# Unused matmuls in the pauses of the batch norms, and ahead of the last sums but one of each round

## The chip, the cores and the metric

The kernel runs on one core of one Trainium2 chip. The metric is the device time of one execution in microseconds (us). A core has TensorE (PE, matrix products), VectorE (DVE), ScalarE (ACT), GpSimd (POOL) and DMA queues; each engine works through its own instructions in order and waits on semaphores for the others. TensorE's clock is granted at one of two levels: a share of 1.00 in the profile is 2.4 GHz, 0.50 is 1.2 GHz.

## The reference

A graph of 3125 nodes with 64 features and 50000 edges, sorted by destination. Four networks follow one another, each added to its input and layer-normalised. Cut to what matters:

```python
x = _layernorm(x + gat(x))        # 3 layers of graph attention, 8 heads
x = _layernorm(x + rgcn(x))       # 2 layers, one 64x64 weight for each of 65 relations
x = _layernorm(x + gin(x))        # (1 + eps) * x + segment_sum(x[src], dst)
x = _layernorm(x + weighted(x))   # the one below

agg = segment_sum(h[src] * edge_weight[:, None], dst)
x = agg + h
x = relu(bn(x @ W1 + b1, gamma1, beta1))
x = relu(bn(x @ W2 + b2, gamma2, beta2))
# bn: gamma * (x - mean over nodes) * rsqrt(variance over nodes + 1e-5) + beta
```

## The kernel before

Nodes lie in 25 tiles of 128, edges in chunks of at most 128 that share one node tile. There are 416 steps of one chunk each; 8 steps are a half, so that a round over the edges has `HV` = 52 halves, numbered 0 to 51. GpSimd gathers the source rows of each chunk from a table in DRAM (indirect DMA, lines 650 and 668) and TensorE adds them to the sums of their nodes: for every step one matmul of a one-hot matrix (128 edges x 128 nodes, made by VectorE, lines 1562 and 1564) with the gathered rows, into the PSUM place of that tile (`add`, line 1216).

There are three rounds for the attention layers and then four of this kind, written in `add_gathered` and `add_mixed`: first relational, second relational, plain (`gin`) and weighted (`wgin`). Only 49 of the 52 halves have gathered rows to wait for (`LOADS` = 49); the last three sum what is there already. So the last four sums, halves 48 to 51, stand behind the last gathered row one after the other. The order on TensorE is the order in which the code is written. A half first loads its eight places into registers and then waits for its one-hots. In the first relational round TensorE also looks up edge counts for the next half (line 1205) ahead of each sum.

`keep_busy(n)` (line 980) issues n matmuls of the identity with a constant, 512 columns wide in bf16, into PSUM bank 7. Nobody reads their result and they wait for nothing. Before, 16 stand ahead of half 48, 3 ahead of half 51, 10 ahead of the first projection of the batch norms and 16 ahead of the second, there behind the turn of the scales.

After the weighted round come the two batch norms (`l` = 0 and 1). Each projects the nodes (`project`: turns on TensorE, line 959, copied to `xT` by ScalarE, multiplied with the weights, line 969, biased into `w1` by VectorE), sums the columns over all nodes (`add_columns`, line 1314, a matmul with ones; a long one for each eight tiles and a short one for the last), lets VectorE subtract the mean and ScalarE square, and sums the squares the same way. VectorE makes the scale of each feature; for `l` = 1 TensorE turns it into a column (line 1325), which ScalarE applies in the second projection.

Of the kernel before, what the change touches and what calls it, by code (L numbers as in the profile page):

```python
# [129 lines left out]
def build(nc, a, out):  # L130
    with ExitStack() as ctx:
# [176 lines left out]
        def counts_ps(g):  # L308

            return ps[:, 5 + g, 0:4 * REL].rearrange("p (s c) -> p s c", c=REL)  # L310
# [11 lines left out]
        HV = 2 * ITERS  # L322
# [181 lines left out]
        def _(sp):  # L504
# [23 lines left out]
            for l, (pj, _) in tuple(enumerate(gats))[1:]:  # L528
                sp.dma_start(wn[:, l, 0:D], a[f"L0_gnn_W{l + 1}"]).then_inc(pj.w.sem, 16)
                for k, n in enumerate((f"L0_gnn_a_src{l + 1}", f"L0_gnn_a_dst{l + 1}")):  # L530
                    broad(att[:, l, k, :], a[n].rearrange("h c -> (h c)"), pj.w)
                broad(gat_bias[:, l, :], a[f"L0_gnn_b{l + 1}"], pj.w)
# [3 lines left out]
            for l, (ex, _) in enumerate(rels):  # L536
                broad(rel_bias[:, l, 0, :], a["L1_gnn_bias"][l], ex.vec)
                broad(rel_bias[:, l, 1, :], a["L1_gnn_res_b"][l], ex.vec)
# [408 lines left out]
        def _(pe):  # L947
# [29 lines left out]
            def keep_busy(n, bank=7):  # L977

                for _ in range(n):
                    pe.matmul(ps[:, bank, :], ident_h[:], busy_rhs, start=True, stop=True, skip_group_check=True)  # L980
# [7 lines left out]
            def clear_sums():  # L988
                for b in range(BANKS):
                    pe.matmul(ps[:, b, :], ident_h[0:1, :], nothing[0:1, 0:1].broadcast_to([1, 512]), start=True, stop=False, skip_group_check=True)  # L990

            def places(i, q):

                return nc.values_load_multi_w_load_instructions(
                    place[0:1, bass.ds(i * (2 * HALF) + q * HALF, HALF)], engines=(mybir.EngineType.PE,),
                    min_val=0, max_val=(BANKS - 1) * 512 + (PERBANK - 1) * PITCH,
                    skip_runtime_bounds_check_because="a step's tile is a count of TILES - 1 comparisons, "
                                                      "so its place is one of the TILES places")[1]

            def slots(half):  # L1000

                return nc.values_load_multi_w_load_instructions(
                    place[0:1, bass.ds(half * HALF + STEPS, HALF)], engines=(mybir.EngineType.PE,),
                    min_val=0, max_val=(SLOTS - 1) * D,
                    skip_runtime_bounds_check_because="a step's slot is its chunk's number modulo SLOTS, times D")[1]
# [186 lines left out]
            def add_gathered(r, before):  # L1192
                before.acc_read.wait(pe, 1)
                clear_sums()

                counting = r.kind == "rel" and r.layer == 0

                def look(half, q):
                    to = places(0, half)
                    r.turned.wait(pe, half + 1)  # L1200
                    if not (isinstance(half, int) and half == 0):
                        pe.wait_ge(rel_taken, half * 2)
                    for k in range(HALF):
                        for m in range(2):
                            ins = pe.matmul(counts_ps(k // 4)[:, k % 4, :], onehot_T[:, q, k, :], nodeq[:, 1 + m, bass.ds(to[k], REL)],  # L1205
                                            start=m == 0, stop=m == 1, skip_group_check=True)
                    ins.then_inc(rel_looked, 1)

                def add(half, q, part, landed):
                    to = places(0, half)  # L1210
                    row = slots(half)
                    r.hot.wait(pe, half + 1)
                    if landed is not None:
                        r.gathered[part].wait(pe, landed)
                    for k in range(HALF):
                        ins = pe.matmul(flat[:, bass.ds(to[k], D)], onehot[:, q, k, :], rows_flat[:, bass.ds(row[k], D)],  # L1216
                                        start=False, stop=False, skip_group_check=True)
                    ins.then_inc(r.summed.sem, 1)
                if r.mixed:
                    add_mixed(r, add)  # L1220
                    return
                if counting:
                    look(0, 0)
                with pe.Fori(0, LOADS // PARTS) as i:
                    for b in range(PARTS):
                        if counting:
                            look(i * PARTS + (b + 1), (b + 1) % 2)
                        add(i * PARTS + b, b % 2, b, i * (16 * HALF) + 16 * HALF)
                for half in range(LOADS - 1, HV):
                    if counting and half + 1 < HV:  # L1230
                        look(half + 1, (half + 1) % 2)
                    if half == LOADS - 1:
                        keep_busy(16)
                    if half == HV - 1:
                        keep_busy(3)
                    add(half, half % 2, 0, 16 * HALF * (LOADS // PARTS) + 16 * SHORT if half == LOADS - 1 else None)

            def add_mixed(r, add):

                def units(g, a, q):  # L1240
                    for t in range(UNITS[q], UNITS[q + 1]):
                        r.tile_hot.wait(pe, g * TILES + (t + 1 - TILES))
                        if t == 0:
                            r.made.wait(pe, g - 1)
                        for k in range(QUAD):
                            ins = pe.matmul(made_ps[k], tile_hot[:, a, t, k * P:(k + 1) * P], x3[:, t, :],  # L1246
                                            start=t == 0 and k % 2 == 0, stop=t == TILES - 1, skip_group_check=True)
                        if t == TILES - 1:
                            ins.then_inc(r.units_done.sem, 1)

                def eight(i, last):
                    for b in range(PARTS):
                        if b % QUAD == 0 and not (isinstance(i, int) and i == 0 and b == 0):
                            r.made.wait(pe, i * 2 + b // QUAD)
                        add(i * PARTS + b, b % 2, b, i * (16 * (HALF - 1)) + 16 * r.pool_rows(b, 1))
                        if not (last and b >= QUAD):
                            units(i * 2 + (b // QUAD + 1), (b // QUAD + 1) % 2, b % QUAD)
                r.parts_ready.wait(pe, 1)
                eight(0, False)
                with pe.Fori(1, LOADS // PARTS - 1) as i:  # L1260
                    eight(i, False)
                eight(LOADS // PARTS - 1, True)
                keep_busy(16)
                for half in range(LOADS - 1, HV):
                    if half == HV - 1:
                        keep_busy(3)
                    add(half, half % 2, 0, 16 * r.pool_rows(0, LOADS // PARTS) + 16 * SHORT if half == LOADS - 1 else None)
# [43 lines left out]
            for l, pj in enumerate(bns):  # L1311
                def add_columns(of, k):
                    t0, t1 = EIGHTS[k]
                    ins = pe.matmul(ps[:, 3, 0:(t1 - t0) * D], ones[:], of[:, t0:t1, :].rearrange("p t f -> p (t f)"),  # L1314
                                    start=k == 0, stop=k == 3, skip_group_check=True)
                    if k == 3:
                        ins.then_inc(bn_total, 1)

                def also(g):
                    if g and g % 2 == 0:  # L1320
                        pj.out.wait(pe, g)
                        add_columns(w1, g // 2 - 1)
                if l:
                    pe.wait_ge(scales_made, 1)
                    pe.transpose(ps[0:D, 2, 0:P], st[:, 5, :], ident[:]).then_inc(scale_turned, 1)
                keep_busy(16 if l else 10)
                project(3 + l, pj, w1 if l else y, D, also)
                pe.wait_ge(bn_part, l + 1)
                add_columns(w1, 3)
                for k in range(4):  # L1330
                    pe.wait_ge(bn_squared, 4 * l + k + 1)
                    add_columns(w2, k)
# [668 lines left out]
```

## Time and profile before

| | |
|---|---|
| median of 3 runs | 4178.83 us (4173.57 to 4180.07) |
| the profiled execution | 4178.87 us |
| its span, first to last instruction | 4176.6 us |
| mean granted clock of TensorE | 0.601 |
| busy: TensorE, its weight loads, VectorE, ScalarE, GpSimd | 61%, 53%, 50%, 9%, 63% |

The profile shows one execution. Its span leaves out 2.3 us around the first and last instruction. The busy shares are averages over stages with different limits; what a stage waits for is seen in its own rows.

### The profile page before, as it was taken

The numbers are of one execution on the slowest core, as the hardware profiler recorded it, in microseconds if no ns is written. First come the engines' busy times: TensorE is split into PE (matmuls) and PEld (weight loads), VectorE is DVE, ScalarE is ACT, GpSimd is POOL, SyncE is SP. The second block draws the span as 40 slices with busy tenths as digits, with TensorE's granted clock in tenths as the row PEclk, the third lists the DMA queues.
The fourth block names the chain that finished last, engine by engine and source line by source line (L and its number), as shares of the span: only waits on it lengthen the run. The fifth ranks groups of instructions, "written<-read, shape, count | busy, mean of one in ns | idle before, by whom it ended". The sixth has DMA issues, their size and how long they took to land.

```text
span 4176.6 us, 54898 instructions
## 1 busy us (share of the span) xinstructions
PE 2557.9 (61%) x15413; PEld 2209.5 (53%) x15451; DVE 2085.4 (50%) x4717; ACT 370.2 (9%) x1011; POOL 2648.6 (63%) x2751
## 2 busy tenths in 40 slices
PE   7678774666665666749444458633334666556666
PEld 5578763666654666624444444333333666456654
DVE  7555434334443333465556565422227666387743
ACT  1000000000000000035000004200000000000001
POOL 4777755777737777710777760377775777577771
PEclk7555555555565555569555559755556777677767
DMA  2222212222212222329422217511111111111110
GB/s 55 62 60 63 60 39 62 55 54 57 56 47 54 56 54 54 69 120 383 92 53 52 51 34 302 207 27 26 26 26 33 31 30 29 29 32 30 27 26 12
DMA packets 175237, 275.38 MB, mean 66 GB/s; under 512 B 88577, under 2 KB 91097, under 8 KB 162613
## 3 DMA queue, kind: packets, MB, share of 16 engines
q0 software_dynamic: 87552, 94.95, 12.6%
q1 hardware_dynamic: 85977, 177.49, 12.3%
q10 hardware_dynamic: 1584, 1.28, 0.2%
q8 instruction: 79, 1.29, 0.1%
q14 instruction: 45, 0.37, 0.0%
HBM read 161.45 MB, written 110.86 MB: 65 GB/s over the span
## 4 chain that ended last, share of the span: by engine, by line
POOL 58%; issue 20%; PE 15%; DVE 4%; DMA 2%; ACT 1%; POOLq 0%; SPq 0%; DVEq 0%; ACTq 0%
POOL ring L668 31%; POOL ring L650 24%; PE ps L1300 7%; POOL arena L650 3%; PE ps L1216 2%; PE ps L1150 2%; PE ps L980 1%; PE ps L985 1%; PE ps L969 1%; DMA ring<-x_table,idx_now 1%; PE ps L1152 1%; PE ps L1314 0%; DMA gat_nodes<-ends_table 0%; DMA ring<-rel_table,idx_now 0%; PE ps L959 0%
## 5 line engine op out<-in xcount | busy, mean ns | idle before, releaser
L650 POOL DMA_INDIRECT ring<-gat_table,idx_now x1120 | 1071.4, 957 | 404.7 <-issue 340.7
L1216 PE MATMUL ps<-ring,onehot 128*128 x3328 | 666.0, 383 | 941.1 <-DMA ring<-rel_table,idx_now 530.0
L1216 PEld LDWEIGHTS ps<-ring,onehot 128*128 128x128 f32 x3328 | 632.0, 292 | 980.5 <-issue 980.3
L668 POOL DMA_INDIRECT ring<-rel_table,idx_now x782 | 748.1, 957 | 593.4 <-ACT idx_now L876 356.0
L1150 PE MATMUL ps<-arena 128*128 128x80 f32 x2496 | 834.2, 438 | 62.4 <-issue 60.8
L668 POOL DMA_INDIRECT ring<-x_table,idx_now x694 | 662.6, 955 | 267.0 <-issue 208.8
L1150 PEld LDWEIGHTS ps<-arena 128*128 128x128 f32 x2496 | 661.7, 324 | 75.5 <-issue 75.0
L1152 PEld LDWEIGHTS ps<-pick_ends,arena 128*88 128x88 f32 x2496 | 502.6, 260 | 0.0
L1152 PE MATMUL ps<-pick_ends,arena 128*88 128x4 f32 (+1 forms) x2496 | 458.0, 254 | 0.0
L1564 DVE TENSOR_SCALAR onehot<-iota,node_of,count 128x128 f32<-128x128 f32 x832 | 224.0, 372 | 393.4 <-PE ps L1216 385.6
L1842 DVE TENSOR_SCALAR arena<-ps,tile_code 128x512 bf16<-128x512 f32 x550 | 367.1, 737 | 0.3 <-DVE gat_nodes L1872 0.2
L1699 DVE TENSOR_TENSOR_SCAN arena<-by_segment,ps 128x128 f32<-128x128 bf16 (+1 forms) x78 | 32.8, 421 | 546.3 <-PE ps L1113 546.3
L1300 PE MATMUL ps<-arena,x3T 128*128 128x512 bf16 (+1 forms) x1324 | 279.7, 368 | 2.6 <-ACT x3s L903 0.9
L1246 PE MATMUL ps<-gat_nodes,arena 128*128 128x192 bf16 x2200 | 262.4, 295 | 0.0
L1246 PEld LDWEIGHTS ps<-gat_nodes,arena 128*128 128x128 bf16 x2200 | 251.0, 124 | 7.9
L1113 PE MATMUL ps<-ident,arena 128*128 128x128 f32 x78 | 36.5, 467 | 354.1 <-ACT arena L842 354.1
L1713 DVE TENSOR_REDUCE arena<-ps 128x128 f32<-128x384 f32 x156 | 86.7, 556 | 284.7 <-PE ps L1121 283.7
L1113 PEld LDWEIGHTS ps<-ident,arena 128*128 128x128 f32 x78 | 14.6, 187 | 364.3 <-ACT arena L842 320.4
L1300 PEld LDWEIGHTS ps<-arena,x3T 128*128 128x128 bf16 x1350 | 128.8, 99 | 134.9 <-issue 5.7
L1555 DVE TENSOR_SCALAR onehot_T<-arena,part 128x1024 bf16<-128x1024 bf16 x208 | 104.4, 503 | 189.5 <-PE ps L1205 172.6
L1909 DVE COPY arena<-ps 128x512 f32<-128x512 f32 x200 | 138.3, 692 | 115.8 <-PE ps L1300 115.8
L650 POOL DMA_INDIRECT arena<-gat_table,idx_now x128 | 133.3, 1041 | 83.7 <-ACT idx_now L705 45.0
(316 smaller groups left out, 2500.6 us busy)
## 6 DMA issues: line engine op xcount, KB each, us to landing
arena<-node_rows SPq DMA_DIRECT2D x208, 256.0 KB, 3.2
rel_table<-arena SPq DMA_DIRECT2D x48, 1056.0 KB, 4.0
rel_table<-arena SPq DMA_DIRECT2D x48, 1024.0 KB, 3.9
ring<-gat_table,idx_now POOLq DMA_INDIRECT x1120, 2.5
ring<-rel_table,idx_now POOLq DMA_INDIRECT x782, 2.4
ring<-x_table,idx_now POOLq DMA_INDIRECT x694, 2.4
arena<-in_L_gnn_W SPq DMA_DIRECT2D x4, 1040.0 KB, 8.6
gat_nodes<-ends_table SPq DMA_DIRECT2D x3, 1000.0 KB, 4.8
```

The lines of the kernel that those rows point to most:

```text
L650: pool.indirect_dma_start(out=rows_at(r, i, b)[:, k, :], out_offset=None, in_=gat_table, in_offset=bass.IndirectOffsetOnAxis(ap=idx_now[:, ...
L668: pool.indirect_dma_start(out=rows[:, b * HALF + k, :], out_offset=None, in_=table, in_offset=bass.IndirectOffsetOnAxis(ap=idx_now[:, b, k ...
L1150: pe.matmul(flat[:, bass.ds(to[k], D + 2 * HEADS)], edge_hot[:, a, s, :], msg[:, a, s, HEADS:], start=False, stop=False, skip_group_check= ...
L1152: ins = pe.matmul(ends_ps[:, 4 * s:4 * s + 4], msg[:, a, s, :], pick_ends[:, bass.ds(i * RUN + s, 1), :].squeeze(1), start=True, stop=True ...
L1216: ins = pe.matmul(flat[:, bass.ds(to[k], D)], onehot[:, q, k, :], rows_flat[:, bass.ds(row[k], D)], start=False, stop=False, skip_group_ch ...
L1246: ins = pe.matmul(made_ps[k], tile_hot[:, a, t, k * P:(k + 1) * P], x3[:, t, :], start=t == 0 and k % 2 == 0, stop=t == TILES - 1, skip_gr ...
L1300: ins = pe.matmul(ps[:, bank_of(slot, n), 0:m], x3T[:, slot, turned, :], w_part[k][:, n * 512:n * 512 + m], start=k == 0, stop=k == 2)
L1555: v.tensor_scalar(onehot_T[:, q].rearrange("p k e -> p (k e)"), node_rows_in[:, slot, :], part[:, 0:1], None, ALU.is_equal).then_inc(r.tur ...
L1564: ins = v.tensor_scalar(onehot[:, q, k, :], iota[:], c(node_of), c(scale), ALU.is_equal, ALU.mult)
L1713: v.tensor_reduce(of_dst[:, h * HALF:(h + 1) * HALF, :], looked_ps.rearrange("p s (m c) -> p s c m", m=3), X, ALU.add).then_inc(r.of_dst.s ...
L1842: v.tensor_scalar(tile_hot[:, a, t, :], codes_ps, tile_code[:, t:t + 1].bitcast(F32), None, ALU.is_equal)\
L1909: v.tensor_copy(stage[:, slot, n * 512:(n + 1) * 512], ps[:, bank_of(slot, n), :]).then_inc(ex_.out_v.sem, 1)
```

## The change

Five unused matmuls are added ahead of half 50 in all four rounds. In each batch norm nine are added between the sums of columns and the sums of squares. Ahead of the first projection there are eight instead of ten. The sixteen ahead of the second projection are taken out, and twelve are put ahead of the wait for the scales.

```diff
@@ add_gathered @@
                     if half == LOADS - 1:
                         keep_busy(16)
+                    if half == HV - 2:
+                        keep_busy(5)
                     if half == HV - 1:
                         keep_busy(3)
                     add(half, half % 2, 0, 16 * HALF * (LOADS // PARTS) + 16 * SHORT if half == LOADS - 1 else None)
@@ add_mixed @@
                 keep_busy(16)
                 for half in range(LOADS - 1, HV):
+                    if half == HV - 2:
+                        keep_busy(5)
                     if half == HV - 1:
                         keep_busy(3)
@@ batch norms @@
                 if l:
+                    keep_busy(12)
                     pe.wait_ge(scales_made, 1)
                     pe.transpose(ps[0:D, 2, 0:P], st[:, 5, :], ident[:]).then_inc(scale_turned, 1)
-                keep_busy(16 if l else 10)
+                else:
+                    keep_busy(8)
                 project(3 + l, pj, w1 if l else y, D, also)
                 pe.wait_ge(bn_part, l + 1)
                 add_columns(w1, 3)
+                keep_busy(9)
                 for k in range(4):
                     pe.wait_ge(bn_squared, 4 * l + k + 1)
                     add_columns(w2, k)
```

On TensorE, at the end of the weighted round, between the last sum of half 49 and the register loads (`TENSOR_LOAD`) of half 50, a piece of the difference:

```order
 L1216 ISA
 L1216 MATMUL ps<-ring,onehot 128x64
+L980 MATMUL ps<-iota_k,ident_h 128x512 x5
 L994 TENSOR_LOAD place
 L1002 TENSOR_LOAD place
```

The five stand ahead of the loads of the next half, which the sequencer can do while they run. On TensorE again, from the last sum of half 51 to the first turns and products of the first projection:

```order
 L1216 ISA
 L1216 MATMUL ps<-ring,onehot 128x64
-L980 MATMUL ps<-iota_k,ident_h 128x512 x10
+L980 MATMUL ps<-iota_k,ident_h 128x512 x8
 L959 MATMUL ps<-ident,y 64x128 x8
 L969 MATMUL ps<-wn,xT 128x64 x4
```

Only their number differs. On TensorE once more, from the last sum of columns of the first norm (the short one) over the sums of squares to the turn of the scales; L1318 and L1330 are the lines 1314 and 1325 of before, moved down by the added ones:

```order
-L1314 MATMUL ps<-work,ones 128x64
-L1314 MATMUL ps<-work,ones 128x512 x3
-L1314 MATMUL ps<-work,ones 128x64
-L1325 MATMUL ps<-ident,st 64x128
-L980 MATMUL ps<-iota_k,ident_h 128x512 x16
+L1318 MATMUL ps<-work,ones 128x64
+L980 MATMUL ps<-iota_k,ident_h 128x512 x9
+L1318 MATMUL ps<-work,ones 128x512 x3
+L1318 MATMUL ps<-work,ones 128x64
+L980 MATMUL ps<-iota_k,ident_h 128x512 x12
+L1330 MATMUL ps<-ident,st 64x128
```

Unused matmuls now stand on both sides of the sums of squares, and none between the turn of the scales and the second projection, which follows these rows.

## Rows read from the trace of the kernel before

**Rows 1.** The page, chain of work that ended last: shares of the span by engine.
```profile
POOL 58%; issue 20%; PE 15%; DVE 4%; DMA 2%; ACT 1%; POOLq 0%; SPq 0%; DVEq 0%; ACTq 0%
```

**Rows 2.** The same chain from 4060 us to the end; start, us, what.
```profile
by line: PE ps L1314 14.9%; PE ps L1216 12.3%; PE ps L980 12.2%; PE ps L969 10.7%; POOL ring L668 10.5%; issue 5.8%; PE ps L959 4.6%; DMA ring<-x_table,idx_now 2.1%; DVE small L1601 1.6%; DVE work L1971 1.6%; DVE work L1973 1.6%; DVE work L
...
4076.78 2.50 DMA ring<-x_table,idx_now
```

**Rows 3.** Timeline of TensorE, end of weighted round; start, us, engine, line, [idle before <- releaser].
```profile
4090.87 1.99 PE L1216 MATMUL ps<-ring,onehot 128*128 x16 [0.40 <-issue]
4093.26 3.48 PE L1216 MATMUL ps<-ring,onehot 128*128 x16 [0.40 <-issue]
4096.96 1.06 PE L980 MATMUL ps<-iota_k,ident_h 128*128 128x512 bf16 x2 [0.22 <-issue]
4097.82 3.52 PE L1216 MATMUL ps<-ring,onehot 128*128 x16
...
4104.58 0.60 PE L959 MATMUL ps<-ident,y 128*64 128x128 f32 x4
```

**Rows 4.** Stretches: length, busy (x instructions) PE, PEld, DVE, ACT, POOL, granted clock, DMA.
```profile
4121.00:4124.00 3.00, 3.00 (x4) 1.04 (x4) 0.53 (x3) 0.95 (x3) 0.00 (x0) 0.50 0.00 0
...
4128.00:4131.00 3.00, 2.82 (x7) 1.06 (x7) 0.00 (x0) 0.15 (x1) 0.00 (x0) 0.50 0.00 0
4131.00:4133.00 2.00, 2.00 (x11) 0.95 (x10) 0.00 (x0) 0.00 (x0) 0.00 (x0) 0.99 0.00 0
4144.00:4148.00 4.00, 2.49 (x14) 1.74 (x14) 1.92 (x6) 0.43 (x1) 0.00 (x0) 1.00 0.00 0
...
4149.00:4154.00 5.00, 4.81 (x6) 2.19 (x7) 1.06 (x4) 1.48 (x4) 0.00 (x0) 0.50 0.00 0
...
3158.00:3169.00 11.00, 9.45 (x72) 8.08 (x71) 4.98 (x18) 0.00 (x0) 0.00 (x0) 0.99 0.00 1
3624.00:3636.00 12.00, 8.96 (x69) 7.76 (x68) 5.07 (x20) 0.00 (x0) 0.00 (x0) 1.00 0.01 2
4088.00:4093.00 5.00, 4.42 (x34) 3.72 (x32) 2.24 (x9) 0.00 (x0) 0.00 (x0) 1.00 0.01 2
...
4094.00:4103.00 9.00, 8.78 (x36) 7.24 (x37) 2.68 (x9) 0.00 (x0) 0.00 (x0) 0.50 0.01 2
2493.00:2509.00 16.00, 13.01 (x70) 12.07 (x70) 11.26 (x34) 0.00 (x0) 0.00 (x0) 0.50 0.00 1
```

**Rows 5.** Timeline of TensorE, ends of the first relational and the plain round.
```profile
2499.99 3.67 PE L1216 MATMUL ps<-ring,onehot 128*128 x16 [0.81 <-issue]
...
3629.74 1.99 PE L1216 MATMUL ps<-ring,onehot 128*128 x16 [0.40 <-issue]
3631.78 0.59 PE L980 MATMUL ps<-iota_k,ident_h 128*128 128x512 bf16 x2
3632.22 1.99 PE L1216 MATMUL ps<-ring,onehot 128*128 x16
```

**Rows 6.** Timeline of TensorE in the batch norms.
```profile
4116.96 1.29 PE L1314 MATMUL ps<-work,ones 128*128 128x512 f32 x4 [0.29 <-DVE work L1584]
4120.65 4.71 PE L1314 MATMUL ps<-work,ones 128*128 128x512 f32 x8 [2.40 <-ACT work L940]
4127.56 0.40 PE L1325 MATMUL ps<-ident,st 128*64 128x128 f32 x1 [2.20 <-DVEq L1970]
4128.18 4.82 PE L980 MATMUL ps<-iota_k,ident_h 128*128 128x512 bf16 x15 [0.22 <-issue]
4132.84 1.04 PE L959 MATMUL ps<-ident,work 128*64 128x128 f32 x8
...
4149.19 5.81 PE L1314 MATMUL ps<-work,ones 128*128 128x512 f32 x8 [2.40 <-ACT work L940]
```

**Rows 7.** Timeline of VectorE from the last sums to the first projection.
```profile
4101.37 2.08 DVE L1626 TENSOR_TENSOR y<-ps,x 128x384 f32<-128x384 f32 x5 [6.32 <-PE ps L1216]
...
4103.61 0.15 DVE L1943 TENSOR_SCALAR cols<-part 128x1 f32<-128x1 f32 x1 [0.16 <-DVE y L1626]
```

## The prediction

> **What bounds the kernel now.** I read the page first, its chain of work. GpSimd (POOL), which gathers table rows, holds 58% of it, TensorE (PE) 15% [rows 1]. The change issues no DMA, so the rounds' long middles stay as they are, and I look only for places where PE ends last. Asked for the chain of the last 120 us, the trace names one last gathered row (DMA), and after it mostly PE: the column sums L1314, the round's sums L1216, the unused matmuls L980 themselves and the projections L969 and L959 [rows 2]. So from the last rows of a round on, PE's speed is on the path, and what the change can move is small beside 4178.87 us: about 10 us for each of four round ends, and about 50 us of batch norms.
>
> Third, the timeline of PE there. After the last row has landed, the halves of a round are summed one behind the other. At full clock a half takes 2.39 us from start to start (4090.87 to 4093.26), 0.40 of it a pause in which PE's sequencer loads registers. From the third half on the same kernel line is slow: 3.48 us busy where it was 1.99 [rows 3]. The table of stretches says why: granted clock 1.00 (2.4 GHz) until 4093, 0.50 (1.2 GHz) from 4094 to 4103 [rows 4]. What PE did before it fell was short sums with two pauses of 0.40 us. In the third round (plain sums) and the second relational one the same halves kept 1.00 and 0.99 to the end; in the first relational round all of the end ran at 0.50 [rows 4]. So of four round ends two keep the clock and two don't.
>
> The batch norms show it more plainly. PE stands 2.40 us before the squares' sums of each, and these sums then run at 0.50 for most of their 4.71 and 5.81 us. It then stands 2.20 us for the scales, and the 16 unused matmuls behind that pause start at 0.50 as well [rows 4, 6].
>
> **The change, part by part.**
>
> *Prices.* An unused matmul takes (3632.22 - 3631.78)/2 = 0.22 us at full clock [rows 5] and (4097.82 - 4096.96)/2 = 0.43 us at half [rows 3]. They do not wait for anything and stand ahead of the register loads of the half, so they cover that pause: with three between two halves at full clock the halves start 3632.22 - 3629.74 = 2.48 us apart [rows 5], against 2.39 with none [rows 3]. Three cost 0.09 us net; five cost 0.09 + 2 x 0.22 = 0.53 us. At half clock five are 2.13 us less the 0.40 that they cover: 1.7 us.
>
> *Five unused matmuls in the second relational and the plain round.* Both keep their clock [rows 4], so there is nothing to win: +0.5 us each, **+1.0**.
>
> *The same in the first relational round.* All its end is at half clock. Here the pause ahead of the half is 0.81 us [rows 5], so five cost 2.13 - 0.81 = +1.3 us if the clock stays low. If they bring it back, the last half falls from about 3.5 to 2.0 and the three unused ones from 1.3 to 0.65, a gain of about 2.1, and with part of the half before (up to 1.0) 3.1: between +1.3 and -1.8. I take **0**, near the middle.
>
> *The same in the weighted round.* The second pause becomes work. I take it that the clock then holds, because the third round held it over the same halves with the same pauses [rows 4], so the fall here is a near thing. Counted by the round's 52 halves, half 50 starts at 4090.87 + 2.39 + 0.53 = 4093.79, half 51 at + 2.48 = 4096.27, and its sums end 1.99 later, at 4098.26, against 4097.82 + 3.52 = 4101.34: **-3.1**. Bounds: this, and +1.7 if the clock falls all the same.
>
> *Eight unused matmuls for ten ahead of the first projection.* VectorE reads the sums from 4101.37 for 2.08 us and marks the last tile until 4103.76 [rows 7]; PE starts only at 4104.58 [rows 3], because ten unused ones (begun at half clock) are in its way. Now eight take 8 x 0.22 = 1.8 us, and VectorE needs 2.4: PE starts at about 2.55 after the sums' end, where it was 3.24: **-0.7**. With the clock still low eight take 3.4 and the gain is 0.
>
> *Nine in each pause of 2.40 us.* 9 x 0.22 = 1.98 us at the clock of 1.00 that the projection ends with [rows 4]; they end before the squares are ready, so they cost nothing. If they keep the clock, the sums take, at the least, half of the wholly slow 5.81, 2.9 us; at the most three times 1.29, 3.9, from the row where a long and a short sum take that together [rows 6]. The second and third do not wait, so I take 3.0: 4.71 - 3.0 = **-1.7** and 5.81 - 3.0 = **-2.8**. If the clock were low, nine would take 3.9 us, 1.5 more than the pause, in each.
>
> *Sixteen out of the path, twelve ahead of the wait.* Before, PE turns the scales at 4127.56, is ready at 4128.18 and runs sixteen until the turns of the next projection start at 4132.84: 4.66 us with everyone behind them waiting [rows 6]. Now these turns follow the scales directly. Who is late next is ScalarE, which needs the scale column; it copies a 64 x 1 tile, and the first turn of a tile group takes longer than that, so I give it nothing. The twelve stand ahead of the wait, 12 x 0.22 = 2.6 us beside a pause of 2.20 in which VectorE works, and so end some 0.3 late: -4.66 + 0.3 = **-4.4**. At half clock they take 5.1 and are 2.9 late: -1.8.
>
> Sum: 1.0 + 0 - 3.1 - 0.7 - 1.7 - 2.8 - 4.4 = -11.7 us. Against the profiled execution's own 4178.87 that is 4167.2; the median of the three runs, 4178.83, is the same time. The tail after the second norm (from 4155) is VectorE's and isn't changed.
>
> **The rivals.** About 0.2% (8.4 us) is what a measurement of this kernel can tell from no change.
>
> 1. *As forecast*, all norm pauses bridged, the weighted round held: 4164 to 4170. Chance 0.57.
> 2. *More*: as 1, and the first relational round gets its clock back, or the halves now held would have fallen in an ordinary run: 4161 to 4164. Chance 0.08.
> 3. *The fall in the sums is not a matter of the second pause, but of the moment.* Four ends of the same halves gave two outcomes, which speaks for it. Then the change may meet a fall in the weighted round: -3.1 becomes +1.7, the 0.7 is gone, and the twelve and nine still work: 4167.2 + 3.1 + 1.7 + 0.7 = 4172.7, or 4171 to 4174. Chance 0.20. The Trainium skill says it in "TensorE: Matmul & The Clock Gate", section "Part 1: The HAM clock gate (the "warmup" mystery)": one and the same kernel measured 6, 11 or 14 slow matmuls at its start, depending on where the gate stood. By that rule the two outcomes are chance, and the 6.5 us between the three runs agree with it, though no row here shows their clocks.
> 4. *The second projection loses its cover.* The sixteen brought PE to full clock before it (0.50 from 4128 to 4131, 0.99 from there to 4133). If the clock falls in the short wait after the twelve, the projection starts at half clock and loses up to the 3 us that the sixteen spent there: 4167.2 + 3 = 4170.2. Against it: the wait that is left is under half a microsecond. Chance 0.09.
> 5. *The change doesn't do what it says*: the matmuls run, the clock is as before, each gain of it missing; only the sixteen leave the path: within 0.2%, about 4177. Chance 0.03.
> 6. *Slower: unused matmuls at half clock stand in front of real ones.* It decides when the clock is low at the end of the projections. Nine twice: +3.0; sums wholly slow: +1.1; five four times at 1.7: +6.8; twelve late by 2.9; and only the 4.66 comes back: 4178.9 + 9.1 = 4188. Against it: the sixteen raised the clock in front of the second projection (4128 to 4133), and the second projection ends at 1.00 [rows 4]. Chance 0.03.
>
> **How the numbers follow.** The time is that of case 1's sum, 4167.2. Its own range is 4164 to 4170; cases 3 and 4 push the upper end to 4173.5 and case 2 the lower to 4162.5, which leaves out part of 3, of 2, and 5 and 6. Faster by over 0.2% (under 4170.5): cases 1 and 2, most of 4 and a little of 3, 0.74. Within 0.2%: 0.23. Slower: 0.03.
>
> **What would show it.** In the profile after: clock 1.00 from the last projection's start to the end of the second norm's sums; the squares' sums 3.0 us each; the turns of the second projection some 0.7 us behind the scales' turn instead of 5.3; the weighted round's last halves 2.9 and 2.5 us apart at 1.00; the two held rounds 0.5 us longer. The forecast is wrong above all if the sums after the nine are still slow, if PE is not ready when the scales are, or if the clock falls between the last halves.

## The result and the profile after

The changed kernel took 4169.57 us, median of 18 runs (4160.5 to 4182.73), against 4178.94 (4169.16 to 4189.19) of the kernel before in as many: a ratio of 0.9979, 95% interval 0.997 to 0.9987. That is 9.4 us less where 11.7 were forecast, and inside the range. A second series (below) gave 4176.97, ratio 0.9988 (0.9973 to 1.0003). So the gain is real in the first and not told from nothing in the second, and there the runs of the changed kernel spread over 40 us and those of before over 18 (22 and 20 in the first). Why is what the experiments are about.

The profiled execution of the changed kernel was by chance its slowest: 4182.73 us, 3.9 more than the profiled one of before. It shows both what worked and what didn't. In what follows, a stage is "held" when it runs at full clock throughout and has "fallen" when it runs at half clock for a part of it. The first three groups below are timelines of TensorE (start, us, engine, line, [idle before <- releaser]); TensorE's lines of after are up to 5 higher (L1318 is L1314 of before, L1330 is L1325). The end of the weighted round, which answers to [rows 3]:

```profile
4087.05 1.99 PE L1216 MATMUL ps<-ring,onehot 128*128 x16 [0.53 <-DMA ring<-x_table,idx_now]
4089.41 1.99 PE L1216 MATMUL ps<-ring,onehot 128*128 x16 [0.37 <-issue]
4091.24 1.24 PE L980 MATMUL ps<-iota_k,ident_h 128*128 128x512 bf16 x5
4092.32 1.89 PE L1216 MATMUL ps<-ring,onehot 128*128 x16
4094.05 0.81 PE L980 MATMUL ps<-iota_k,ident_h 128*128 128x512 bf16 x3
4094.70 1.89 PE L1216 MATMUL ps<-ring,onehot 128*128 x16
4096.43 1.89 PE L980 MATMUL ps<-iota_k,ident_h 128*128 128x512 bf16 x8
4099.14 1.06 PE L959 MATMUL ps<-ident,y 128*64 128x128 f32 x8 [0.82 <-DVEq L1955]
```

All four halves are summed at full clock, 2.91 and 2.38 us apart where the sum had 2.92 and 2.48, and the first projection starts 2.55 us after the last sum. The norms, which answer to [rows 6]:

```profile
4100.44 1.10 PE L969 MATMUL ps<-wn,xT 64*128 64x64 f32 x8 [0.23 <-ACT xT L722]
...
4105.35 1.97 PE L969 MATMUL ps<-wn,xT 64*128 64x64 f32 x8
...
4121.77 3.87 PE L980 MATMUL ps<-iota_k,ident_h 128*128 128x512 bf16 x9
4125.47 2.91 PE L1318 MATMUL ps<-work,ones 128*128 128x512 f32 x8
4128.22 2.75 PE L980 MATMUL ps<-iota_k,ident_h 128*128 128x512 bf16 x12
4130.81 0.27 PE L1330 MATMUL ps<-ident,st 128*64 128x128 f32 x1
4130.92 1.04 PE L959 MATMUL ps<-ident,work 128*64 128x128 f32 x8
...
4152.08 4.05 PE L980 MATMUL ps<-iota_k,ident_h 128*128 128x512 bf16 x9
4155.92 2.98 PE L1318 MATMUL ps<-work,ones 128*128 128x512 f32 x8
```

The sums of squares take 2.91 and 2.98 us (4.71 and 5.81 before) and the second projection's turns start 0.11 us behind the turn of the scales (5.28 before). But both projections are slow: eight products of a tile group take 1.97 us, where the projection of best, far below, has 1.10 throughout. The table of stretches (length, busy of PE, PEld, DVE, ACT, POOL, granted clock, DMA), against [rows 4]:

```profile
4092.00:4101.00 9.00, 7.95 (x59) 6.08 (x57) 3.82 (x13) 1.06 (x2) 0.00 (x0) 1.00 0.00 0
4102.00:4122.00 20.00, 19.91 (x67) 13.65 (x66) 2.67 (x8) 2.57 (x5) 0.00 (x0) 0.50 0.00 1
...
4126.00:4132.00 6.00, 5.95 (x29) 3.08 (x27) 1.66 (x4) 0.77 (x3) 0.00 (x0) 1.00 0.00 0
4132.00:4135.00 3.00, 2.54 (x20) 2.27 (x20) 0.42 (x1) 1.85 (x3) 0.00 (x0) 1.00 0.00 0
4136.00:4152.00 16.00, 15.91 (x51) 10.69 (x51) 2.17 (x6) 2.54 (x4) 0.00 (x0) 0.50 0.01 1
```

The clock was full when the projection began (4099.14) and fell by 4102. What TensorE did before that was 0.82 us of waiting, eight turns, 0.23 us of waiting for ScalarE, eight products (1.10 us, as fast as held ones) and the next turns. It then stayed at half for 20 us, though TensorE was busy 19.91 of them, and was full again from 4126, behind the nine unused matmuls. The same again from 4136. The first projection took 22.84 us, the second 21.37, where before they took 13.67 and 13.95.

The two profiled executions can be set against each other piece by piece, from before to after: the last gather of the weighted round is issued 1.4 us earlier and that round's end is 3.3 shorter, the first projection starts 0.7 sooner behind it, the first norm takes 3.5 us more (28.26 to 31.78) and the second, up to the end of its sums of squares, 5.8 more (22.16 to 27.98). That adds up to +3.9 us, the whole difference. So in this execution the gains of the forecast were there and the two fallen projections took back more than them.

The first relational round's end, in which the forecast had put the fives at nothing, against [rows 5]:

```profile
2499.02 2.01 PE L980 MATMUL ps<-iota_k,ident_h 128*128 128x512 bf16 x5
2500.87 1.89 PE L1216 MATMUL ps<-ring,onehot 128*128 x16
2502.60 0.81 PE L980 MATMUL ps<-iota_k,ident_h 128*128 128x512 bf16 x3
2503.88 1.99 PE L1216 MATMUL ps<-ring,onehot 128*128 x16 [0.47 <-DVE onehot L1571]
```

Here the clock was back behind the five, and both halves behind them run at full. The forecast took all of this end for slow. Its first half was not: in the kernel before as well half 48 took 1.99 us, and the clock fell behind it.

### The profile page after: what moved, and what is told of

The parts are those of the page before. It is cut to its first block, busy times and chain, and to the rows that moved or that the text cites. A ratio compares the mean times of both kernels' runs of the same rounds, so it can differ in the third digit from the quotient of the medians.

```text
span 4180.5 us, 54999 instructions
## 1 busy us (share of the span) xinstructions
PE 2576.0 (62%) x15482; PEld 2217.4 (53%) x15483; DVE 2085.8 (50%) x4717; ACT 370.2 (9%) x1011; POOL 2645.1 (63%) x2751
## 4 chain that ended last, share of the span: by engine, by line
POOL 57%; issue 19%; PE 16%; DVE 4%; DMA 2%; ACT 0%; POOLq 0%; SPq 0%; DVEq 0%; ACTq 0%
POOL ring L668 31%; POOL ring L650 23%; PE ps L1304 7%; POOL arena L650 3%; PE ps L1150 2%; PE ps L1216 2%; PE ps L980 1%; PE ps L985 1%; PE ps L969 1%; DMA ring<-x_table,idx_now 1%; PE ps L1152 1%; PE ps L1318 0%; DVE arena L1849 0%; DVE onehot L1571 0%; DMA gat_nodes<-ends_table 0%
```

## Experiments

To compare executions that start their ends at different moments, I measured in each trace: the **end of a round**, from the issue of its last gather to the end of its last sum; and a **norm**, from its projection's first turn to that of the next. The theory that the experiments try is that of the **uncovered start**: a projection falls because of the pauses at its start that no unused matmul fills, the 0.51 us (0.23 in the first norm) between first turns and first products above all.

### The two halves of the change, each alone

`rounds_only` has only the fives:

```diff
+                    if half == HV - 2:
+                        keep_busy(5)
```

> Only the five unused matmuls ahead of half 50 in the four rounds; the batch norms are those of before. Forecast's theory: two rounds 0.5 us longer, the weighted one up to 3.1 shorter where its clock would fall, so the median is 0 to 3 us under before (4176 to 4179). Rival, that the norms' edits alone carry the gain and the fives are pure cost: 1 to 3 us over before (4180 to 4182). In the profile the last halves of all four rounds should start 2.4, 2.9 and 2.5 us apart at full clock.

4170.19 us, median of 11 runs; ratio 0.9981 (0.9971 to 0.999): 8 us, more than either expectation. In its profile the ends took 19.08, 12.45, 12.48 and 12.55 us, against 21.68, 12.3, 12.17 and 15.81 of before, and the first projection began 0.7 earlier, though the ten ahead of it are still there.

`norms_only` has the rest of the change and no fives.

> Only the edits of the batch norms (8 for 10, 9 twice, 16 out and 12 ahead of the wait). Forecast's theory: 8.9 to 9.6 us under before, about 4170, with runs close together. Rival (the projections lose their cover): in the changed kernel's profile both projections fell to half clock shortly after their start and ran 19 us instead of 12.5, so each run loses 0, 7 or 14 us by chance; then the median is 4 to 9 us under before (4170 to 4175) and the runs spread over 20 us.

4172.11 us (11 runs); ratio 0.9982 (0.9973 to 0.9991), 7.5 us. Its profile shows both projections held, 13.69 and 13.95, the sums of squares 3.01 each. So the edits do not slow the projections as such. The two halves together would give some 15 us if they added up; the whole gave 9. Each of the three gains is known to about 4 us either way, so the missing 6 us are hardly more than what the runs can tell from nothing.

### The nine alone

```diff
                 add_columns(w1, 3)
+                keep_busy(9)
```

> Only the nine unused matmuls ahead of the sums of squares of both norms; ten and sixteen stay ahead of the projections. Forecast's theory: sums of squares of 2.9 us at full clock, the sixteen entered at full clock or soon falling, so 4.5 us under before (4174), a little less if the pause for the scales drops the clock. Rival (the sums were slow only in the profiled execution, and mostly fast in others): under 2 us.

4175.41 us (11 runs); ratio 0.999 (0.9981 to 0.9999), 4 us. Its profile has both sums of squares at 3.01, as the forecast's term says; the rival, that they were mostly fast already, falls in `many_before` below.

### Sixteen norms in one profile

One execution shows two projections, which is no share. So these three kernels, and later many_nine, repeat the second norm until there are sixteen, at sixteen moments of the clock. Their output is not the reference's, and each was run once, so that only stretches within their profiles are compared:

```diff
-        bns = [Projection(3 + l, f"bn{l}_w") for l in range(2)]
+        bns = [Projection(3 + l, f"bn{min(l, 1)}_w") for l in range(16)]
```

> The kernel before with 16 batch norms in place of 2: norms 3 to 16 repeat the second one, with its weights, on what stands in w1, so the output is not the reference's. It is a measurement of 16 projections at 16 moments of the clock in one profile; the last 15 stand right behind sixteen unused matmuls. Theory of the uncovered start: sixteen unused matmuls bring the clock back and 0 to 2 of the 15 projections fall; a projection takes 14 us held and 20 to 23 fallen. Forecast's theory (projections hold their clock by themselves): none. Sums of squares: mostly 4.7 to 5.8 us.

> The changed kernel with 16 batch norms in place of 2, repeated in the same way (output not the reference's): twelve unused matmuls ahead of the wait for the scales, none between it and the projection, nine ahead of the squares' sums. Theory of the uncovered start: 3 to 9 of the 15 projections fall to half clock and take 20 to 23 us. Forecast's theory: none falls, all take 14. Sums of squares in both: 3.0 us.

> The start-covered kernel with 16 batch norms in place of 2 (output not the reference's): as the changed one, with three unused matmuls between the first turns and the first products of each projection. Theory of the uncovered start: 0 to 2 of 15 projections fall, each held one 0.1 to 0.3 us longer than 14. If the falls come from elsewhere in the projection: as many as without the cover, 3 to 9.

The covered kernel holds three unused matmuls against the wait between first turns and first products, in a PSUM bank that nobody reads any more, and twelve for eight ahead of the first projection:

```diff
                     if g + 1 < len(GROUPS):
                         turn(g + 1)
+                    if g == 0 and cover:
+                        keep_busy(cover, 0)
                     pj.xT.wait(pe, g + 1)
...
-                    keep_busy(8)
+                    keep_busy(12)
```

| last 15 norms of 16 | projections fallen | held projection | sums of squares | mean norm (14 that have a next) |
|---|---|---|---|---|
| many_before | 0 | 13.95 | 4.40 to 5.81 | 28.8 |
| many_nine (below) | 1 | 13.95 | 2.99 to 3.01 | 27.0 |
| many_after | 4, one of them short | 13.95 | 2.91 to 3.01 | 24.0 |
| many_covered | 0 | 14.01 | 3.01 | 22.0 |

The counts of falls are those that the theory of the uncovered start expected, and the forecast's, none fallen, is not met. But 4 of 15 against 0 of 15, in one execution each, is not many, and norms of one length meet the clock in a regular order, so they are not fifteen separate trials. What adds weight is that all six projections of the three kernels with covered starts and two norms, below, were held too. The table leaves out the first norm, which in many_before stood behind ten unused matmuls and fell (21.16 us): the kernel before is not free of such falls.

A norm with a projection that fell for good took 30.51 us, a held one 21.89: the price is 8.6 us, 7.4 to 7.7 of them in the projection and most of the rest because nine unused matmuls at half clock outlast the pause that they are to fill. The eleventh norm of many_after fell too, but its clock came back inside the projection, with no unused matmul in it, and it took 25.15 us. Its stretches:

```profile
4342.00:4348.00 6.00, 6.00 (x21) 3.82 (x19) 0.56 (x2) 1.32 (x2) 0.00 (x0) 0.50 0.01 3
4349.00:4354.00 5.00, 4.71 (x26) 3.10 (x25) 1.46 (x5) 1.23 (x2) 0.00 (x0) 1.00 0.00 0
```

The start and the fall of the sixth norm of many_after, timeline of TensorE:

```profile
4210.58 1.04 PE L959 MATMUL ps<-ident,work 128*64 128x128 f32 x8
4212.12 1.10 PE L969 MATMUL ps<-wn,xT 64*128 64x64 f32 x8 [0.51 <-ACT xT L724]
4213.16 0.63 PE L959 MATMUL ps<-ident,work 128*64 128x128 f32 x4
4213.71 1.10 PE L969 MATMUL ps<-wn,xT 64*128 64x64 f32 x8
4214.75 0.94 PE L959 MATMUL ps<-ident,work 128*64 128x128 f32 x4
4215.61 1.97 PE L969 MATMUL ps<-wn,xT 64*128 64x64 f32 x8
```

and its clock before and after, beside the norm before it (first row), which had the same instructions with the same pauses and held:

```profile
4189.00:4202.00 13.00, 12.20 (x80) 9.11 (x79) 2.93 (x8) 5.03 (x8) 0.00 (x0) 1.00 0.00 0
4211.00:4214.00 3.00, 2.49 (x21) 1.96 (x19) 0.42 (x1) 1.62 (x3) 0.00 (x0) 1.00 0.02 5
4216.00:4231.00 15.00, 14.91 (x49) 10.21 (x49) 2.17 (x6) 2.50 (x4) 0.00 (x0) 0.50 0.00 0
```

In many_covered the 0.51 us is filled and all sixteen norms run at one clock:

```profile
4107.00:4459.00 352.00, 336.65 (x1828) 213.83 (x1843) 124.57 (x305) 116.58 (x207) 0.00 (x0) 1.00 0.00 1
```

> The kernel with only the nine, with 16 batch norms in place of 2 (norms 3 to 16 repeat the second, output not the reference's): nine ahead of the squares' sums, sixteen still behind the turn of the scales. It prices the move of the sixteen by itself. Forecast's term of 4.7 us less 0.3: a norm takes 21.9 + 4.4 = 26.3 us and no projection falls. If the clock stays full from the squares' sums on, sixteen take only 3.4 us and a norm 25.2 us, and the term was mis-sized by 1.1; falls of projections should be few, 0 to 3 of 15.

It moves only the sixteen. A held norm took 26.84 us in ten and 25.15 in three of the fourteen (sixteen unused ones of 5.1 or 3.5 us), so the move is worth 26.84 - 21.89 = 4.95 us of a held norm, but 27.0 - 24.0 = 3.0 with the falls that it brings. The expected 26.3 lies between its two lengths; the sixteen do not always meet the full clock that the sums leave, since TensorE still stands 2.21 us for the scales.

### Covers, in the real kernel

> The changed kernel with its projections' starts covered: twelve instead of eight unused matmuls ahead of the first projection, and three (into a free bank) in both projections between the first turns and the first products, where TensorE waits 0.5 us for ScalarE. Rival theory (projections fall at their uncovered start, 7 us each): fewer such falls, 2 to 5 us under the changed kernel's median, about 4165 to 4167, and both projections at full clock in the profile. If the falls have nothing to do with the start, it costs 0.2 to 1 us over the changed kernel (4170) and the projections fall as often.

4166.18 us (7 runs); ratio 0.9969 (0.9958 to 0.998), 13 us, and both projections held, as the theory of the uncovered start expects. Its profile also showed a fall that nobody had forecast, in the ends of the second relational and the plain round, 18.15 and 18.48 us. Timeline of TensorE in the first of them (in this kernel the sums are L1218, the unused ones L982):

```profile
3148.80 4.61 PE L982 MATMUL ps<-iota_k,ident_h 128*128 128x512 bf16 x16
3154.35 1.99 PE L1218 MATMUL ps<-ring,onehot 128*128 x16 [0.93 <-DMA ring<-rel_table,idx_now]
3156.72 2.86 PE L1218 MATMUL ps<-ring,onehot 128*128 x16 [0.38 <-issue]
3159.36 2.34 PE L982 MATMUL ps<-iota_k,ident_h 128*128 128x512 bf16 x5
3161.50 3.52 PE L1218 MATMUL ps<-ring,onehot 128*128 x16
```

The sixteen end 0.93 us before the last rows land, and behind half 48 comes another pause; the clock falls in half 49, and the five then run at half clock, 2.14 us from start to start, in front of slow sums. That is the sixth rival's mechanism, in a place where I had not looked for it. The wait ahead of half 48 tells which ends fall so. Among the 39 ends of the last three rounds in all thirteen profiles, TensorE stood 0.93 to 1.33 us there in six, and in all six the clock fell in half 49; it stood 0.78 us or less in the other 33, and half 49 held in all of them. The longest wait that held is in the plain round of the changed kernel:

```profile
3623.33 1.99 PE L1216 MATMUL ps<-ring,onehot 128*128 x16 [0.78 <-DMA ring<-x_table,idx_now]
3625.73 2.00 PE L1216 MATMUL ps<-ring,onehot 128*128 x16 [0.40 <-issue]
```

So the next kernel covers these two pauses: 20 for 16, and 3 ahead of halves 49 and 50.

> The start-covered kernel with the round ends covered too: 20 unused matmuls for 16 ahead of half 48, 3 ahead of half 49, 3 for 5 ahead of half 50. The start-covered kernel's profile lost 6 us in each of two round ends, where the clock fell over the wait for the last rows and the uncovered pause behind half 48. If this is frequent, 2 to 6 us under the start-covered kernel: 4161 to 4165; if rare, the same 4166 to 4167, since held ends stay 12.5 us long.

4161.77 us (7 runs); ratio 0.9966 (0.9951 to 0.998). Its last three rounds ended in 12.66, 12.23 and 12.36 us, but the first relational one went back to 21.38. Its stretches show why:

```profile
2478.00:2490.00 12.00, 11.27 (x82) 7.84 (x81) 9.76 (x32) 0.00 (x0) 0.10 (x1) 1.00 0.02 4
2491.00:2498.00 7.00, 6.78 (x32) 6.36 (x32) 4.39 (x16) 0.00 (x0) 0.00 (x0) 0.50 0.00 0
```

The twenty and the three ahead of half 49 held the clock through halves 48 and 49, both 1.9 to 2.0 us long; then it fell behind the three ahead of half 50 and a pause of 0.59 us, and halves 50 and 51 were slow. So here the clock fell later than in the other kernels, and nothing behind it brought it back. The next kernel returns to 16, 0 and 5 there.

> The start-covered kernel with 20 unused matmuls ahead of half 48 and 3 ahead of halves 49, 50 and 51 in the last three rounds, and 16, 0, 5 and 3 in the first relational one, whose end kept 2.4 us less only with five. Theory of uncovered starts: round ends 19.3, 12.5, 12.5 and 12.5 us after the last gather's issue, both projections at full clock, median 4158 to 4162. If the fall depends on the moment alone and not on the cover, ends of 18.4 us come back in about one of four and the median is 4164 to 4167.

```diff
-                        keep_busy(16)
-                    if half == HV - 2:
-                        keep_busy(5)
+                        keep_busy(16 if counting else 20)
+                    if half == HV - 2 or (half == LOADS and not counting):
+                        keep_busy(5 if counting else 3)
```

(and 20, and 3 ahead of halves 49 and 50, in `add_mixed`.) 4161.92 us (4152.55 to 4165.86, 5 runs), against 4180.05 of the kernel before beside it; ratio 0.9958 (0.9946 to 0.9971), 18 us less. Ends of 19.31, 13.18, 12.32 and 12.3 us, both projections held. Timeline and stretches of its weighted round's end and first norm:

```profile
4075.69 1.89 PE L1218 MATMUL ps<-ring,onehot 128*128 x16
4077.42 0.81 PE L982 MATMUL ps<-iota_k,ident_h 128*128 128x512 bf16 x3
4078.07 1.89 PE L1218 MATMUL ps<-ring,onehot 128*128 x16
...
4084.55 2.75 PE L982 MATMUL ps<-iota_k,ident_h 128*128 128x512 bf16 x12
4087.26 1.06 PE L959 MATMUL ps<-ident,y 128*64 128x128 f32 x8
4088.16 0.81 PE L982 MATMUL ps<-iota_k,ident_h 128*128 128x512 bf16 x3
4088.90 1.10 PE L971 MATMUL ps<-wn,xT 64*128 64x64 f32 x8
```

```profile
4075.00:4085.00 10.00, 10.00 (x80) 8.56 (x79) 4.52 (x17) 0.00 (x0) 0.00 (x0) 1.00 0.01 2
4087.00:4101.00 14.00, 13.71 (x87) 9.84 (x86) 3.08 (x9) 3.63 (x7) 0.00 (x0) 1.00 0.01 1
```

No pause is left between the halves (2.38 us apart with three in between, no more than the 2.39 of two with none), nor between the turns and the products.

> The changed kernel once more, beside the best one on the same chip, for a direct comparison and a second profile of it. Its first profile belonged to its slowest run, with both projections at half clock. Theory of uncovered starts: about one projection in four falls, so a second profile most likely shows one or none at half clock and a time of 4162 to 4172; median 4167 to 4171. If the change itself slowed the projections, both are again at half clock.

4176.97 us (4155.61 to 4195.34, 12 runs) on the same chip; ratio 0.9988 (0.9973 to 1.0003). The expectation of one fallen projection or none was wrong: its profile (4190.1 us) has both slow again, 21.89 and 21.51, and the end of the weighted round too:

```profile
4088.74 1.99 PE L1216 MATMUL ps<-ring,onehot 128*128 x16 [1.33 <-DMA ring<-x_table,idx_now]
4091.10 3.26 PE L1216 MATMUL ps<-ring,onehot 128*128 x16 [0.37 <-issue]
4094.15 2.34 PE L980 MATMUL ps<-iota_k,ident_h 128*128 128x512 bf16 x5
4096.28 3.52 PE L1216 MATMUL ps<-ring,onehot 128*128 x16
```

The first projection here began at half clock, was at full by its first products (1.10 us) and fell again after a wait of 0.17 us, less than the theory has in view. Yet one of the runs took 4155.61 us, less than any of the first 18. The change itself does not slow the projections always (norms_only held both, many_after 11 of 15); it leaves them open.

## Why the prediction was right, and where it was not

The time lies in the range, near the sum, but the sum came out by two misses of opposite sign: the first relational round gave 2.4 us that it had put at nothing, and projections fell whose clock it had taken for granted.

- *Nine in each pause*: forecast -1.7 and -2.8. The held sums take 3.01 us in every kernel that has them: 4.71 - 3.01 = 1.70 and 5.81 - 3.01 = 2.80. Right in mechanism and size, where the projection ahead holds the clock. Where it has fallen, the nine run at half clock and the sums start 1.1 to 1.2 us later.
- *Sixteen out of the path*: forecast -4.4, measured 5.28 - 0.11 less the 0.23 by which the twelve are late (2.20 to 2.43), so -4.94 against the profile of before. The cover for the late end was right; I had left 0.5 us too much ahead of the turns. When the sixteen meet a fuller clock, as in nine_only (3.59 us), the same move gives 1.7 less.
- *Weighted round*: -3.1, measured 15.81 to 12.49, -3.3, in the first pair of profiles. But in after_again the same end took 18.88, 3.1 more than before, and of the six profiles with the fives three held this end and three fell in it. The forecast had that as its third rival, at 0.20, with +1.7. That the first profile held was in part luck.
- *Eight for ten*: -0.7, measured 3.25 to 2.55. The size came out, but the clock did it and not the two matmuls: rounds_only, with ten at full clock, has 2.55 too, since then VectorE ends last either way (TensorE waits 0.39 us for it behind ten, 0.82 behind eight). With the clock low eight took until 3.21 in after_again, the bound of nothing; twelve met a low clock once, in many_covered, and took until 4.87.
- *First relational round*: set at 0 between +1.3 and -1.8. It is the term that was mis-sized: all six kernels with a five there ended in 19.1 to 19.4 us (best too), all five without in 21.7 to 21.8, so -2.4. I had weighed whether the clock comes back as an even chance; with the five it came back each time, in seven profiles. The premise was off as well: half 48 of this end ran at full clock before the change already, so the five bring back a clock that fell behind it.
- *Second relational and plain round*: +0.5 each, measured +0.2 and +0.4 when held. Over the last three rounds of all profiles, without the fives (before, norms_only, nine_only, many_before, many_nine) 7 of 15 ends were partly slow, at 15.1 to 16.3 us, the others near 12.2; with them (after, rounds_only, start_covered, many_after, many_covered, after_again) 13 of 18 took about 12.5 and 5 took 18.2 to 18.9. The means are 13.9 and 14.2, so by these the fives did not pay. But two falls are mixed in this. Where TensorE stood 0.78 us or less ahead of half 48, the clock fell in half 50 in 6 of 14 ends with nothing in the pause ahead of it, and in none of 13 with the five: means of 13.7 and 12.5 us. Where it stood 0.93 or more, the clock was lost in half 49 already, with the fives (5 of 18 ends) or without (1 of 15), and then the five only add to the cost, 6 us against 4.2. An estimate from these means for an execution without a long wait is 2.4 + 3 x 1.2 = 6 us for all the fives, where rounds_only gained 8. With 20 and three times three (all_covered, best) 6 of 6 took 12.2 to 13.2.
- *The step that failed* is the fourth rival, "the second projection loses its cover", and the step in the sum behind it, that projections hold full clock by themselves. I gave it 3 us and 0.09, for the second only. It costs 8.6 us (10.1 in the first norm of the changed kernel's profile, 31.78 against 21.64 in norms_only), meets either projection, and happened in 4 of 15 norms of many_after and all 4 projections of the two profiles of the changed kernel. My argument against it, a wait of under half a microsecond, looked at the wait before the turns and not at the 0.51 us behind them, nor at the 0.82 us ahead of the first. And I priced it at the 3 us that sixteen unused matmuls had spent at half clock, as if a projection would bring the clock back as soon; of the eight slow ones in those three profiles, seven ran at half clock to their end and one, the eleventh of many_after, did not.
- The third rival, falls by the moment, holds beside it: in many_after the same instructions with the same pauses held in the fifth norm (21.89 us) and fell in the sixth (30.51). The Trainium skill says in "TensorE: Matmul & The Clock Gate", section "Part 1: The HAM clock gate (the "warmup" mystery)", that one kernel shows different numbers of slow matmuls at its start, by where the gate stands. The two norms agree with it in kind.

What is shown, and what is not? Shown: projections fall in the changed kernel at 8.6 us each, and with starts and ends covered the kernel gains 18 us, its interval (0.9946 to 0.9971) clear of the changed kernel's beside it (0.9973 to 1.0003); with the starts alone the gain is larger too, but the intervals overlap. Not shown: that the whole gives less than its halves because of these falls. The 6 us are near the noise, and norms_only has the same norms and should lose as much by them; an estimate from many_after, whose mean norm takes 2.1 us more than a held one, is 4.2 us for two norms, in either kernel. Runs without a profile cannot settle it, since they give only a mean clock of the whole execution (0.598 to 0.604 in the changed kernel, 0.597 to 0.603 in the kernel before, beside rounds_only). Open is also why both profiles of the changed kernel had both projections fallen and norms_only none, and which pause decides in the first projection, where the covered kernels change the number ahead of it and the fill behind the first turns together. In the second only the fill is changed.

## What to carry to other kernels

Unused matmuls buy time reliably only if every pause up to the end of the dependent work is covered: with a start left open 4 of 15 projections fell, and three of them ran to their end at half clock. So look for the next uncovered pause behind the one that is bridged, put a few cheap ones there (three cost at most 0.09 us where they cover a register load), and count falls over many repeats in one profile, not in one execution. Taking out unused matmuls from the path is worth their whole length, but they may have been what held the clock for the work behind them: with the sixteen ahead 1 of 30 repeated projections fell, without them 4 of 15.

## What was not expected of the hardware

- In the changed kernel's first projection TensorE was busy 19.91 of 20 us and the clock stayed at 0.50; it was 1.00 behind the nine unused matmuls. It is no rule: in the eleventh norm of many_after the clock came back inside the projection, between 4348 and 4349.
- The five ahead of half 50 in the first relational round raised the clock (0.55 mean from 2493 to 2500, 1.00 from 2501 to 2506) and so it was in all seven profiles that have them. With twenty ahead of half 48 and three ahead of halves 49 and 50 (all_covered) the clock held until 2490 and then fell.
- A faster filler can end too early: with sixteen of them mostly at full clock (0.78 and 0.79 on average), TensorE stood 0.93 and 1.33 us for the last rows, and the clock fell in half 49 in both, as in the four other ends with such a wait.
